# A fused cross-attention and NF4 feed-forward block on eight cores: new orders of work and loads, five more terms on ScalarE, and a row of products ahead of the first mask

## What was changed

The two tables are new: the program order of all engines, and the order of the loads. TensorE gets 24 products of the identity with itself (`RUN_UP`) ahead of its first real work; their result is overwritten. 26 terms of the chains are made on ScalarE where 21 were, and the scaling of chunk 16 goes from ScalarE to VectorE. Three waits are added on ScalarE, each on its own earlier work on the same tile.

```diff
-RUN_UP = 0
+RUN_UP = 24
-LOADS = [('chunk', 0), ('ctx', 0), ('first_slab', 0), ('chunk', 4), ('first_slab', 1), ('first_slab', 2), ('chunk',
-         6), ('small', 0), ('chunk', 1), ('first_slab', 3), ('chunk', 12), ('slab', 1), ('x', 0), ('slab', 2),
+LOADS = [('chunk', 0), ('small', 0), ('ctx', 0), ('chunk', 1), ('chunk', 4), ('first_slab', 0), ('first_slab', 3),
+         ('first_slab', 1), ('first_slab', 2), ('slab', 1), ('x', 0), ('chunk', 12), ('slab', 2), ('chunk', 6),
...
 AT = {
-    "absmax": [0, 32, 445, 123, 9, 137, 23, 432, 232, 373, 166, 134, 41, 147, 112, 201, 468],
+    "absmax": [0, 12, 363, 154, 20, 218, 106, 475, 296, 366, 274, 348, 77, 174, 396, 568, 492],
-    "add_attention": [637],
+    "add_attention": [632],
-    "add_mask": [[10, 21, 25, 28, 42, 44, 49, 54], [74, 77, 86, 93, 115, 120, 124, 138], [149, 159, 170, 186, 192,
+    "add_mask": [[8, 13, 18, 22, 32, 35, 40, 42], [56, 57, 78, 81, 87, 94, 119, 123], [141, 144, 163, 170, 179, 185,
...
-    "count_chain": [[57, 67, 72, 82, 90, 97, 117], [133, 148, 165, 169, 220, 223, 227], [261, 275, 282, 310, 328, 345,
+    "count_chain": [[37, 41, 52, 55, 63, 97, 105], [124, 132, 148, 172, 187, 223, 231], [241, 270, 283, 302, 312, 342,
...
-    "count_mask": [[7, 11, 14, 20, 22, 24, 31], [34, 39, 47, 50, 63, 79, 100], [111, 125, 139, 143, 173, 183, 188],
+    "count_mask": [[6, 9, 14, 16, 21, 29, 33], [44, 48, 68, 71, 75, 86, 91], [128, 136, 139, 145, 157, 167, 182],
...
-    "mask_of_pair": [[15, 18, 26, 27, 30, 36, 40], [53, 58, 66, 91, 94, 105, 127], [144, 161, 164, 180, 181, 198,
+    "mask_of_pair": [[10, 15, 17, 26, 30, 34, 38], [50, 62, 74, 83, 89, 114, 118], [138, 149, 159, 166, 180, 181,
...
-    "norm_act": [None, None, None, None, None, None, None, None, None, None, None, None, None, None, None, None, 736],
...
-    "project_kv": [[5, 12, 33, 37], [60, 65, 70, 83], [89, 98, 102, 110], [113, 135, 150, 154]],
+    "project_kv": [[27, 46, 49, 53], [61, 66, 70, 73], [98, 101, 107, 109], [146, 152, 155, 158]],
...
+    "norm_act": [],
 }
@@ -818,6 +818,7 @@
 
             def square_k(n):
                 act.wait_ge(kv_ready, n + 1)
+                wait(act, k_squared, n)
                 sums_of_squares(ssq[:, n, :], kv_ps[n]).then_inc(k_squared, 1)
 
             def store_k(n):
@@ -847,6 +848,9 @@
                 act.wait_ge(q_ready, g + 1)
                 if g < 2:
                     act.wait_ge(k_rk, g + 1)
+                if g == 0:
+                    act.wait_ge(k_squared, 2)
+                wait(act, q_squared, g)
                 wait(act, q_rq, g - 1)
                 sums_of_squares(ssq[:, g % 2, :], proj_ps).then_inc(q_squared, 1)
```

More of the change, by code:

```diff
@@ L168 @@
-AT = {
-    "absmax": [0, 32, 445, 123, 9, 137, 23, 432, 232, 373, 166, 134, 41, 147, 112, 201, 468],
-    "add_attention": [637],
-    "add_eps_k": [52, 92],
-    "add_eps_q": [160, 200, 258, 325, 398, 454, 503, 572],
-    "add_mask": [[10, 21, 25, 28, 42, 44, 49, 54], [74, 77, 86, 93, 115, 120, 124, 138], [149, 159, 170, 186, 192,
[3 rows of a table removed]
-    "chain": [[71, 78, 99, 84, 96, None, 108, 116, None, None, 156, 151, 177, 189], [None, None, 210, 215, 185, None,
[5 rows of a table removed]
[L183 to L187, removed]
-    "count_chain": [[57, 67, 72, 82, 90, 97, 117], [133, 148, 165, 169, 220, 223, 227], [261, 275, 282, 310, 328, 345,
-        363], [370, 396, 404, 408, 441, 466, 473], [485, 523, 531, 575, 588, 596, 612], [629, 638, 648, 650, 677, 680,
-        684], [689, 700, 703, 710, 727, 730, 733], [744, 747, 760, 767, 777, 780, 791]],
-    "count_mask": [[7, 11, 14, 20, 22, 24, 31], [34, 39, 47, 50, 63, 79, 100], [111, 125, 139, 143, 173, 183, 188],
[L192 to L203, removed]
-    "mask_of_pair": [[15, 18, 26, 27, 30, 36, 40], [53, 58, 66, 91, 94, 105, 127], [144, 161, 164, 180, 181, 198,
[L205 to L208, removed]
-    "norm_act": [None, None, None, None, None, None, None, None, None, None, None, None, None, None, None, None, 736],
[L210 to L215, removed]
-    "project_kv": [[5, 12, 33, 37], [60, 65, 70, 83], [89, 98, 102, 110], [113, 135, 150, 154]],
[L217 to L233, removed]
-    "store_x": [121, 660],
[L235 to L247, removed]
@@ new lines @@
+LOADS = [('chunk', 0), ('small', 0), ('ctx', 0), ('chunk', 1), ('chunk', 4), ('first_slab', 0), ('first_slab', 3),
+         ('first_slab', 1), ('first_slab', 2), ('slab', 1), ('x', 0), ('chunk', 12), ('slab', 2), ('chunk', 6),
+         ('slab', 4), ('slab', 3), ('chunk', 3), ('mask', 0), ('chunk', 13), ('slab', 5), ('slab', 7), ('chunk', 5),
+         ('slab', 6), ('chunk', 9), ('chunk', 10), ('chunk', 8), ('slab', 8), ('slab', 9), ('slab', 10), ('chunk',
+         11), ('slab', 11), ('chunk', 2), ('chunk', 14), ('chunk', 16), ('slab', 12), ('slab', 13), ('chunk', 15),
+         ('slab', 14), ('chunk', 7), ('slab', 15), ('slab', 17), ('slab', 16), ('slab', 18), ('slab', 19)]
@@ new lines @@
+AT = {
+    "absmax": [0, 12, 363, 154, 20, 218, 106, 475, 296, 366, 274, 348, 77, 174, 396, 568, 492],
+    "add_attention": [632],
+    "add_eps_k": [64, 88],
+    "add_eps_q": [173, 225, 278, 334, 384, 452, 511, 566],
+    "add_mask": [[8, 13, 18, 22, 32, 35, 40, 42], [56, 57, 78, 81, 87, 94, 119, 123], [141, 144, 163, 170, 179, 185,
[3 rows of a table added]
+    "chain": [[43, 47, 58, 54, 60, 72, 69, 96, None, None, 134, 125, 142, 151], [None, 147, 162, 194, 183, None, 206,
[5 rows of a table added]
+    "copy_oT": [220, 277, 333, 395, 449, 513, 571, 615],
+    "copy_pT": [210, 268, 316, 383, 437, 501, 555, 607],
+    "copy_q": [143, 208, 261, 330, 381, 435, 499, 540],
+    "copy_qT": [161, 229, 273, 341, 397, 458, 509, 576],
+    "copy_v": [122, 164],
+    "count_chain": [[37, 41, 52, 55, 63, 97, 105], [124, 132, 148, 172, 187, 223, 231], [241, 270, 283, 302, 312, 342,
+        349], [352, 356, 391, 402, 440, 463, 470], [490, 494, 520, 551, 567, 580, 583], [621, 623, 628, 630, 671, 675,
+        681], [697, 710, 714, 726, 729, 733, 741], [754, 762, 763, 768, 777, 779, 790]],
+    "count_mask": [[6, 9, 14, 16, 21, 29, 33], [44, 48, 68, 71, 75, 86, 91], [128, 136, 139, 145, 157, 167, 182],
+        [191, 199, 217, 234, 238, 244, 264], [280, 287, 290, 308, 324, 345, 359], [388, 399, 407, 413, 417, 427, 451],
+        [467, 485, 516, 524, 528, 543, 560], [589, 597, 602, 611, 617, 635, 639], [644, 649, 655, 679, 692, 699,
+        706]],
+    "down": [[766, 775, 780], [783, 789, 792], [796, 800, 803], [807, 809, 810]],
+    "exp": [195, 248, 298, 365, 422, 478, 534, 593],
+    "gate_or_up": [[[663, 666, 674, 678], [680, 683, 691, 703]], [[None, None, None, None, 705, 709, 716, 719], [None,
+        None, None, None, 731, 735, 738, 742]], [[None, None, None, None, None, None, None, None, 746, 749, 752],
+        [None, None, None, None, None, None, None, None, 757, 761, 769]]],
+    "hidden": [730, 750, 776],
+    "key_weight": [7],
+    "layer_norm": [[65, 80, 111], [636, 641, 650]],
+    "mask_of_one": [5, 45, 130, 197, 305, 404, 504, 592, 668],
+    "mask_of_pair": [[10, 15, 17, 26, 30, 34, 38], [50, 62, 74, 83, 89, 114, 118], [138, 149, 159, 166, 180, 181,
+        193], [211, 216, 226, 251, 257, 263, 292], [317, 318, 336, 347, 351, 369, 377], [414, 420, 424, 442, 459, 464,
+        495], [518, 526, 546, 553, 562, 575, 588], [599, 603, 608, 616, 634, 642, 652], [673, 685, 686, 688, 708, 711,
+        721]],
+    "max_scores": [190, 245, 293, 360, 415, 472, 529, 590],
+    "norm_dve": [4, 31, 460, 168, 39, 269, 120, 558, 328, 438, 339, 581, 103, 228, 549, 669, 715],
+    "norm_k": [85, 100],
+    "norm_p": [203, 259, 306, 374, 430, 491, 545, 601],
+    "one_over_sum": [202, 255, 304, 371, 429, 486, 542, 598],
+    "project": [[237, 239, 246, 260], [288, 294, 300, 309], [340, 353, 361, 368], [405, 408, 421, 428], [454, 457,
+        465, 468], [535, 538, 541, 563], [584, 587, 591, 600], [618, 622, 624, 629]],
+    "project_kv": [[27, 46, 49, 53], [61, 66, 70, 73], [98, 101, 107, 109], [146, 152, 155, 158]],
+    "queries": [[127, 131, 135, 137], [188, 192, 196, 198], [219, 224, 230, 243], [303, 314, 319, 323], [355, 358,
+        364, 367], [411, 418, 425, 432], [481, 482, 489, 493], [514, 521, 527, 530]],
+    "rmax": [2, 23, 412, 165, 36, 256, 117, 544, 321, 385, 310, 497, 95, 212, 536, 626, 694],
+    "root_k": [67, 90],
+    "root_q": [176, 227, 281, 338, 386, 455, 515, 570],
+    "root_x": [84, 643],
+    "safe": [1, 19, 372, 160, 24, 254, 113, 531, 315, 373, 284, 444, 82, 189, 403, 578, 565],
+    "scale_dve": [None, None, None, None, None, None, None, None, [732, 737]],
+    "scale_w12": [[51, 92], [250, 200], [605, 654], [301, 409], [133, 140], [400, 469], [214, 222], [662, 693], [619,
+        638], [707, 690], [519, 537]],
+    "scores": [175, 232, 282, 346, 401, 462, 517, 582],
+    "silu": [720, 740, 759],
+    "square_k": [59, 79],
+    "square_q": [153, 204, 253, 327, 370, 443, 505, 557],
```

(18 more changed lines are left out.)

## The computation

```python
x = x + xattn(layernorm(x), ctx)      # 32 query heads, 8 key heads of 128, D = 512, 128 rows
x = x + ffn(layernorm(x))             # H = 1376

def ffn(x, w1, w2, w3):               # the weights go through NF4, blocks of 64
    gate, up = x @ dq(w1).T, x @ dq(w2).T
    return (silu(gate) * up) @ dq(w3).T

def dq(w):
    flat = w.reshape(-1, 64)
    absmax = max(abs(flat), axis=1)
    normalized = flat / where(absmax == 0, 1, absmax)
    idx = searchsorted((CODE[:-1] + CODE[1:]) / 2, normalized)   # 16 codes
    return (CODE[idx] * absmax).reshape(w.shape)
```

## Baseline

| | |
|---|---|
| time, 3 runs | 219.32 us median (219.28 to 237.93) |
| the profiled execution | 218.68 us; span of its slowest core 216.8 us, of the others 211.8 to 216.3 us |
| busy: TensorE, VectorE, ScalarE, GpSimd | 197.0, 194.8, 189.5, 29.8 us |
| granted TensorE clock | 1.000 of full speed on all cores |
| VectorE idle until its first input has landed | 4.6 us |
| VectorE busy in 0 to 10 us, 10 to 20 us, 200 to 217 us | 3.64, 7.36, 11.42 us |
| ScalarE busy in 0 to 10 us, 10 to 20 us, 20 to 40 us | 6.68, 6.40, 17.85 us |
| scaling of the last w3 chunk (576 columns) on ScalarE | 9 pieces of 338 ns at 192 us |
| a VectorE product over 576 columns | 0.76 us |

### One profiled run, no edit

How to read it: one execution, slowest core, us unless ns; L and a number is a source line. 1 busy time by engine, 2 the same in 40 slices (tenths; PEclk the granted TensorE clock), 3 DMA queues, 4 the chain that set the end, 5 groups by cost and what they waited for, 6 DMA issues and landing times.

```text
span 216.8 us, 4554 instructions; the slowest of 8 cores (211.8 to 216.8 us)
## 1 busy us (share of the span) xinstructions
PE 197.0 (91%) x1664; PEld 143.8 (66%) x1664; DVE 194.8 (90%) x343; ACT 189.5 (87%) x378; POOL 29.8 (14%) x30
## 2 busy tenths in 40 slices
PE   0099998899899989999999999899999999999994
PEld 0057673657476664866775557648766998879994
DVE  1568998969999999989989999997999999999991
ACT  8548899788799999899989899998999999996751
POOL 1000214003010310230040332502000410000000
PEclk9999999999999999999999999999999999999999
DMA  7799999965963580558634707915000000000001
GB/s 160 136 369 329 326 329 298 313 208 145 251 195 100 187 200 6 187 141 252 197 97 159 231 2 216 302 67 197 0 3 0 0 5 0 3 0 2 0 3 48
DMA packets 7029, 30.69 MB, mean 142 GB/s; under 512 B 992, under 2 KB 1632, under 8 KB 4576
## 3 DMA queue, kind: packets, MB, share of 16 engines
q1 hardware_dynamic: 7008, 30.41, 46.4%
HBM read 30.15 MB, written 0.26 MB: 140 GB/s over the span
## 4 chain that ended last, share of the span: by engine, by line
PE 62%; DMA 17%; issue 11%; DVE 6%; POOL 1%; SPq 1%; DVEq 0%; POOLq 0%
PE code_ps L529 14%; DMA slab<-in_slabs 12%; PE attn_ps L611 12%; PE proj_ps L573 7%; DMA w_nat<-in_wff 5%; PE attn_ps L682 3%; PE proj_ps L667 3%; PE code_ps L533 3%; PE s_ps L667 3%; PE turn_ps L667 3%; PE turn_ps L509 2%; PE s_ps L592 2%; PE s_ps L604 2%; PE wT_ps L653 2%; PE wT_ps L509 2%
## 5 line engine op out<-in xcount | busy, mean ns | idle before, releaser
L756 ACT ACTIVATE mask_counts<-w_nat 128x1024 int16<-128x1024 f32 x63 | 65.0, 1053 | 6.2 <-DVE masks L960 3.6
L529 PEld LDWEIGHTS code_ps<-ident_s,masks 128*128 128x128 f16 x960 | 56.9, 98 | 19.0 <-issue 16.9
L529 PE MATMUL code_ps<-ident_s,masks 128*128 128x128 f16 (+1 forms) x960 | 61.0, 219 | 0.3 <-DVE w12T L987 0.2
L767 ACT ACTIVATE chain_counts<-w_nat 128x1024 int16<-128x1024 f32 (+2 forms) x56 | 53.7, 988 | 1.9 <-DVE pos L1006 1.1
L1208 POOL TENSOR_TENSOR rq<-ssq,minus_half 128x4 f32<-128x4 f32 x10 | 19.7, 1966 | 106.7 <-DVE ssq L1075 93.0
L573 PE MATMUL proj_ps<-slab,xT 128*128 128x512 f32 x64 | 31.5, 605 | 2.4 <-DMA slab<-in_slabs 2.4
L611 PE MATMUL attn_ps<-slab,ctx_sb 128*128 128x512 f32 x64 | 31.4, 601 | 1.2 <-DMA slab<-in_slabs 1.2
L923 DVE TENSOR_REDUCE safe<-w_nat 128x16 f32<-128x1024 f32 (+2 forms) x17 | 20.0, 1176 | 11.7 <-DMA w_nat<-in_wff 11.7
L960 DVE TENSOR_SCALAR masks<-mask_counts 128x1024 int16<-128x1024 int16 x63 | 25.4, 423 | 1.4 <-PE code_ps L529 1.4
L549 PE MATMUL proj_ps<-slab,ctx_sb 128*128 128x512 f32 x16 | 9.8, 720 | 10.7 <-DMA slab<-in_slabs 10.7
L943 DVE TENSOR_TENSOR w_nat<-w_nat,rmax 128x1024 f32<-128x1024 f32 (+1 forms) x16 | 19.3, 1207 | 0.0
(11 more groups left out here) (99 smaller groups left out, 323.4 us busy)
## 6 DMA issues: line engine op xcount, KB each, us to landing
slab<-in_slabs SPq DMA_DIRECT2D x19, 1024.0 KB, 9.3
w_nat<-in_wff SPq DMA_DIRECT2D x13, 512.0 KB, 8.5
w_nat<-in_wff SPq DMA_DIRECT2D x3, 480.0 KB, 13.5
slab<-in_slabs SPq DMA_DIRECT2D x4, 256.0 KB, 10.1
w_nat<-in_wff SPq DMA_DIRECT2D x1, 288.0 KB, 15.1
ctx_sb<-in_ctxT SPq DMA_DIRECT2D x1, 256.0 KB, 4.6
x_sb<-in_x SPq DMA_DIRECT2D x1, 256.0 KB, 13.7
out<-slab SPq DMA_DIRECT2D x1, 256.0 KB, 2.0
```

What stands on the lines that cost most here:

```text
L529: mm = pe.matmul(code_bank(a, h)[:, k * P:k * P + tile_rows(c)], mask[:, at:at + P], ident_s[:, s, 0:tile_rows(c)], start=(i == 0 and k == ...
L756: act.activation(to, w, ACT.Relu, bias=bias, scale=scale).then_inc(mask_counted, 1)
L767: act.activation(chain_counts[:, n % CHAIN_RING, 0:chunk_cols(c)], chunk_ap(c), ACT.Relu, bias=bias, scale=scale)\
```

## On the chip

Faster: a run takes 3.1% less time than it did.

The changed kernel takes 212.15 us (median of 4 runs, 211.84 to 212.67) against 219.3 us before: a ratio of 0.9686, 95% interval 0.9651 to 0.9721, so 3.1% or about 7 us less. The prediction said 216.2 us, 213.0 to 219.6 us.

What follows compares the result with a forecast made beforehand. The prediction took VectorE to bound the kernel, with ScalarE and TensorE close behind. From 219.3 us it took 1.5 (start) and 2.6 (VectorE's work) and added 1.0 (waits, collisions): 216.2 us, range 213.0 to 219.6 us.

Steps and rivals of the forecast that it cites:

- What bounds the kernel: Whole kernel: VectorE bounds it, busy 39.89 of 40 us from 160 to 200 us, ScalarE and TensorE close behind.
- VectorE's work: Five terms leave VectorE, 3.3 us, and the last chunk's scaling comes to it, 0.76 us: 2.6 us less.
- ScalarE's 1.7 us more: ScalarE gets 4.7 us of terms and sheds 3.0 us; its slack early and in the middle can take the difference.
- The start: First mask products ahead of the key product, a mask ahead of the second maximum: 1 to 3 us less idle, taken as 1.5.
- The middle: Reordered middle: a few tenths lost to new collisions; with the added waits, 1.0 us of loss in the sum.
- the added waits: Waits added on work just finished: said to cost some tenths of a us, within the 1.0 us loss.
- The terms as a gain of their own: Moving five terms off VectorE and one scaling onto it was entered in the sum as 2.6 us less.
- The 24 products: Products before TensorE's first real work fall into its idle time: no cost, and what they warm does not bound the end.

## Review

### Why the prediction had the direction and not the size

**The main cause.** The kernel gained 7 us because the new orders of work and loads took idle time out of VectorE, most of it stands that came from late transfers, and because VectorE got less work, which with the new orders pays. Over the eight cores the mean span fell by 6.4 us, of which 4.1 us are VectorE's idle time ahead of 160 us and 2.5 us its work (0.2 us more idle time behind 160 us goes against them). With the new orders, but the five terms back on VectorE, the kernel took 215.05 us against 218.51 us for the kernel before; with five more terms on ScalarE and the last chunk's scaling on VectorE, but the old orders, it took 220.16 us against the same 218.51 us. So without the five terms' move the change brings 1.4%, nearly half of its gain, the new division of work at its old places brings a loss of 0.8%, and both together bring 3.1%.

**What bounds the kernel: right.** It was said that VectorE bounds it with two engines close behind, and that its lost microseconds reach the end almost whole. What was saved ahead of 160 us did reach the end: behind it VectorE is idle for 5.65 us in the mean of the cores where it was for 5.49, so next to nothing came back as waiting. (That 1.6 + 2.4 + 2.5 - 0.2 gives the 6.4 us of the fall is no proof, as idle time is the span less the work.) The close second matters more than before: in the changed kernel TensorE's records are unbroken from 20 to 160 us, 140.00 of 140 us, so these rows do not tell VectorE from TensorE there. The runs speak for VectorE: with the five terms put back on it, which gives it 2.3 us and TensorE nothing, the kernel took 215.05 us against 212.15 us.

**VectorE's work: right, in part by luck.** Five terms less and one scaling more was priced at 2.6 us, 3.3 less 0.76. The busy time fell by 2.5 us (194.85 to 192.37 us, mean of 8 cores). But with the five terms alone put back it was 194.70 us, so they are worth 2.3 us and not 3.3, and with the same kind of division at the old places VectorE was only 1.9 us less busy. Part of the difference is that the records of one engine overlap: a term's record is 0.66 us long, but the instruction behind it begins 0.57 us after it. The new orders took 0.6 us more off VectorE than the old places did, which the sum did not have. ScalarE's 1.7 us more was said to find room: it is 1.6 us longer busy (189.50 to 191.08 us) and is idle for 2.8 us between 20 and 160 us, where it was for 7.4 us.

**The start: right in the mean of the cores.** 1.5 us less idle time was forecast for the first 20 us, as mask work goes ahead of the second chunk's maximum and fewer bytes are loaded ahead of that chunk, and the mean of 8 cores is 1.6 us. The second chunk is now loaded behind the context and two loads of 0.5 KB, where it was the context and 256 KB of a slab. Its maximum begins at 11.66 us in the mean of the cores where it began at 12.90, and VectorE waits 2.2 us before it where it waited 3.7. In the four kernels with the new order of loads this mean is 11.0 to 12.2 us, in the four with the old one 12.9 to 13.3 us. The slowest cores do not show it: it is 12.67 us on that of after and 12.54 us on that of before, and these two differ in idle time by only 0.44 us.

**The middle: the step that failed.** The sum put 1.0 us of loss on the added waits, some tenths, and on "a few tenths lost to new collisions in the reordered middle". Instead 2.4 us of idle time went away there in the mean of the cores, and 4.7 us between the two slowest cores. The new tables were read as a risk of new stands before transfers, without counting the stands that the old ones already had. The windows of the kernel before show them on its slowest core (132.47 us of VectorE's work in the 140 us from 20 to 160 us), and so does its timeline: stands of 0.8 to 1.2 us before chunks at 21, 44 and 46 us and before slabs at 42, 81 and 141 us. With the slabs after the fourth loaded over half of their columns, and nothing else changed, the old kernel's idle time in that stretch fell from 4.96 to 3.20 us and its time to 215.51 us against 218.51 us; the changed kernel gained nothing from the same cut (212.32 us, where it takes 212.15 us with full loads). So late landings cost the old orders 1.8 us of idle time there at the least, against the 2.4 us that the change took away, and on no core of the changed kernel does VectorE or TensorE wait for a transfer in that stretch. Of the other 0.7 us no run separates the causes: with the halved slabs VectorE still waited 0.7 us for chunks in the mean, and the waits between engines changed too. What the added waits cost by themselves was not measured either. By size this step is the miss: 1.0 us of loss that did not come and 2.4 us of gain that was not in the sum make 3.4 of the 4.05 us between 216.2 and 212.15 us.

**The terms as a gain of their own: not so at the old places.** The sum treated the 2.6 us as a gain wherever the terms stand. With five more terms on ScalarE and the last chunk's scaling on VectorE, all at their old places, the kernel was 0.8% slower. ScalarE was without a gap and reached two of the terms too late, and VectorE stood 0.9 and 0.6 us before its next step. In the middle it was idle 1.5 us longer too, which no row pins on one wait. With the landings made early the division still cost 0.5% (218.0 us; ratio 0.9919 against 0.9872). That the forecast came out right on this term is luck as far as the reason goes, as it did not ask whether ScalarE gets to the terms in time. In the changed kernel, where what stands ahead of the terms moved on both engines, VectorE waits once on each core for such a term between 160 and 200 us, for 0.2 us.

**The 24 products: right.** They were said to cost nothing and to warm what does not bound the end. Without them the kernel took 212.53 us, ratio 0.9702 (0.9648 to 0.9755) against 0.9686 (0.9651 to 0.9721). The two intervals leave room for an effect of some tenths of a per cent either way. By the trace the first 8 mask products take 1.01 us without the products and 0.61 us with them, and TensorE then waits for a mask until 15.0 or 14.3 us all the same. The Trainium skill, "TensorE: Matmul & The Clock Gate", "Part 1: The HAM clock gate", puts the cost of the slow beginning at under 1% of a typical kernel's span, by estimate at most some 2 us of this one; the two ratios, 0.2% apart, agree with it.

**The spread of the cores.** The time is that of the slowest core. Before, one core lost 7.5 us in the middle where the mean was 5.0; after, the worst lost 3.0 where the mean is 2.5. The forecast went by one core and had no term for it; the slowest core fell by 0.6 us more than the mean.

### What to carry to other kernels

When the change is a new order, first list the idle time of the bounding engine in the old one, by what ended it and over all cores; stands before transfers that landed later than the order assumed can be won back, and here they were most of what the middle gave. Halving the transfers without touching the work shows in one run what late landings cost at the least. Work taken off the bounding engine pays only if its new engine reaches it in time: here five terms (with one scaling the other way) lost 0.8% at their old places, and five terms brought 1.3 to 1.7% in an order made for them. These are not the same five terms, so the size of the contrast is not to be carried over. The Trainium skill, "Perfetto Trace Analysis", section "Optimization Strategy", advises to find the gaps on the engine in question and what each waits for; this case agrees, with 4.1 of the 6.4 us found in such gaps.

### What the runs showed of the hardware that was not expected

The granted clock as recorded does not show the slow beginning. In the run without the 24 products it is recorded as 1.00 all through the first 20 us, while 16 products took 1.91 us that take 1.06 us behind the run-up. With the run-up, TensorE stood from 11.3 to 14.3 us on the slowest core, and a fall is then recorded there:

```profile
12.30:13.30 1.00, 0.00 (x0) 0.00 (x0) 0.63 (x1) 0.23 (x1) 0.00 (x0) 1.00 0.86 262
13.30:14.30 1.00, 0.02 (x1) 0.02 (x2) 1.00 (x3) 0.04 (x1) 0.00 (x0) 0.69 1.02 367
14.30:15.30 1.00, 1.00 (x10) 1.00 (x11) 0.82 (x3) 1.00 (x2) 0.00 (x0) 0.50 1.14 412
15.30:16.30 1.00, 1.00 (x13) 1.00 (x11) 1.00 (x4) 0.96 (x2) 0.00 (x0) 0.50 0.95 395
16.30:17.30 1.00, 1.00 (x14) 1.00 (x13) 1.00 (x3) 0.00 (x0) 0.54 (x1) 0.61 1.00 389
17.30:18.30 1.00, 1.00 (x7) 0.44 (x5) 1.00 (x2) 0.00 (x1) 0.00 (x0) 1.00 1.18 371
```

The level of 0.50 is 1.2 GHz, and the next 32 products took 3.28 us there, nearly the 3.60 us that they take without any run-up. So on this core what was warmed had been lost again by the time it was needed. Four of the eight cores (0, 1, 3 and 4) show this, with 2.8 to 3.4 us for the 32 products. On the other four they took 1.96 us and no fall is recorded, though on core 7 TensorE had stood about as long:

```profile
13.63 1.96 PE L529 MATMUL code_ps<-ident_s,masks 128*128 128x128 f16 x32 [2.79 <-DVE masks L964]
```

A second fall, to 0.81, is recorded in the same execution on cores 4 to 7 between 66 and 72 us, with TensorE busy throughout, and on cores 6 and 7 once more between 112 and 116 us. On the slowest core:

```profile
68.00:70.00 2.00, 2.00 (x18) 1.28 (x17) 2.00 (x5) 2.00 (x12) 0.00 (x0) 0.81 0.43 180
```

The other seven kernels show no fall between 20 and 200 us. These falls go with a mean clock of 0.99 on most cores of the changed kernel, which is faster, where it is 1.00 before; what they cost, no run here separates.
